# A four-layer graph network: marking the entries without an edge shared by VectorE and GpSimd, and TensorE's turn in another order

**Profiler page.** How to read it: one execution, slowest core, us unless ns; L and a number is a source line. 1 busy time by engine, 2 the same in 40 slices (tenths; PEclk the granted TensorE clock), 3 DMA queues, 4 the chain that set the end, 5 groups by cost and what they waited for, 6 DMA issues and landing times.

```text
span 5175.5 us, 115859 instructions
## 1 busy us (share of the span) xinstructions
PE 4887.0 (94%) x43520; PEld 3969.6 (77%) x43520; DVE 3264.6 (63%) x6560; ACT 2766.9 (53%) x5634; POOL 2639.4 (51%) x2394
## 2 busy tenths in 40 slices
PE   7999999999999999999999999999999999999998
PEld 5777777877778777787777777777787777877777
DVE  5748467484764847658376583765838557385673
ACT  5728356283662826638265382753827547284471
POOL 6438174371843718447183471835618256292651
PEclk9999999999999999999999999999999999999999
DMA  4020030200302002021120201203011030110300
GB/s 115 20 78 22 9 91 18 78 22 15 85 18 78 22 22 78 18 78 30 30 62 18 82 27 39 54 18 84 24 43 50 18 84 24 51 48 10 84 16 9
DMA packets 165509, 229.47 MB, mean 44 GB/s; under 512 B 22576, under 2 KB 123696, under 8 KB 164912
## 3 DMA queue, kind: packets, MB, share of 16 engines
q1 hardware_dynamic: 164912, 221.61, 15.6%
HBM read 104.08 MB, written 16.78 MB: 23 GB/s over the span
## 4 chain that ended last, share of the span: by engine, by line
PE 75%; issue 11%; ACT 6%; DVE 4%; POOL 2%; DVEq 0%; ACTq 0%; POOLq 0%
PE psum L1038 12%; PE psum L1055 8%; PE psum L959 8%; PE psum L958 8%; PE psum L957 8%; PE psum L1019 6%; PE psum L1104 4%; PE psum L1193 4%; PE psum L977 4%; ACT row L599 2%; PE psum L985 2%; PE psum L965 2%; PE psum L1133 2%; PE psum L1119 2%; ACT xn L634 1%
## 5 line engine op out<-in xcount | busy, mean ns | idle before, releaser
L774 DVE CUSTOM_DVE_ANT_0 row<-psum,row,we_neg 128x1024 f32<-128x1024 f32 x1024 | 1303.4, 1275 | 275.1 <-issue 240.0
L599 ACT ACTIVATE row<-row,neg_max 128x1024 f32<-128x1024 f32 x1024 | 1175.3, 1148 | 263.6 <-DVE neg_max L774 245.3
L1038 PEld LDWEIGHTS psum<-ident,row 128*128 128x128 f32 x8192 | 955.3, 143 | 278.6 <-ACT row L599 144.5
L497 POOL COPY row<-adj_sided 128x1024 f32 x1024 | 1042.3, 1042 | 227.2 <-PE psum L1038 203.4
L1038 PE MATMUL psum<-ident,row 128*128 128x128 f32 x8192 | 1115.6, 280 | 39.9 <-ACT row L599 12.8
L441 POOL TENSOR_SCALAR var_e<-mv 128x4 f32<-128x4 f32 x128 | 24.9, 195 | 1653.9 <-DVE mv L812 1653.9
L1019 PE MATMUL psum<-ks,qs 96*128 96x512 f32 x2048 | 749.6, 449 | 60.6 <-DVE neg_max L774 38.6
L784 DVE COPY pT<-psum 128x512 f32<-128x512 f32 x1024 | 702.7, 686 | 36.7 <-PE psum L1038 36.2
L609 ACT ACTIVATE pT<-psum 128x512 f32<-128x512 f32 x1024 | 594.3, 580 | 74.7 <-PE psum L1038 72.3
L1055 PE MATMUL psum<-pT,v_sb 128*32 128x128 f32 x16384 | 553.4, 275 | 59.8 <-issue 58.6
L957 PE MATMUL psum<-z_lo,adjT_hi 128*128 128x256 f32 x2048 | 600.0, 293 | 0.0
(11 more groups left out here) (124 smaller groups left out, 7405.5 us busy)
## 6 DMA issues: line engine op xcount, KB each, us to landing
adj_n<-in_adj_dram SPq DMA_DIRECT2D x64, 1024.0 KB, 7.3
x<-in_x_dram SPq DMA_DIRECT2D x32, 1024.0 KB, 5.5
ks<-k_hi SPq DMA_DIRECT2D x256, 128.0 KB, 2.5
qs<-q_hi SPq DMA_DIRECT2D x512, 64.0 KB, 2.0
ks<-k_lo SPq DMA_DIRECT2D x128, 128.0 KB, 2.5
qs<-q_lo SPq DMA_DIRECT2D x256, 64.0 KB, 2.0
out_dram<-y_out SPq DMA_DIRECT2D x32, 512.0 KB, 3.7
w_raw<-in_L_gnn_W_dram SPq DMA_DIRECT2D x1, 512.0 KB, 9.4
```

Source lines behind the costliest of these rows:

```text
L497: nc.gpsimd.tensor_copy(row[:, n % ROW_SLOTS, :], adj_sided[t % 2][:, bass.ds(shift[h], N)])\
L599: nc.scalar.activation(row[:, u % ROW_SLOTS, :], row[:, u % ROW_SLOTS, :], ACT.Exp, scale=-1.0, bias=neg_max[:, u:u + 1], accum_out=row_su ...
L774: nc.vector.tensor_tensor_reduce(row[:, n % ROW_SLOTS, :], score_pair(n), row[:, n % ROW_SLOTS, :], we_neg[:, n % H:n % H + 1], 3e38, ALU. ...
L1038: last = nc.tensor.transpose(pT_bank(k)[:, i * P:(i + 1) * P], row[:, u % ROW_SLOTS, j * P:(j + 1) * P], ident)
```

**Timings so far.**

| what | before |
|---|---|
| median of 3 runs | 5165.23 us (5161.57 to 5166.37) |
| profiled execution | 5177.28 us, span 5175.5 us |
| TensorE busy, share of the span | 4887.0 us, 94% |
| VectorE busy | 3264.6 us, 63% |
| ScalarE busy | 2766.9 us, 53% |
| GpSimd busy | 2639.4 us, 51% |
| from 440 to 460 us (inside one attention), of 20.00 us | TensorE 19.32, VectorE 17.79, ScalarE 17.96, GpSimd 18.92 |
| GpSimd `below` and `above`, mean of one | 2.379 and 2.381 us |

**Computes.**

```python
scores = jnp.einsum('bhid,bhjd->bhij', q, k) / math.sqrt(HD) + edge_bias   # edge_bias = adj * W_e[h]
scores = jnp.where(adj_mask[:, None], scores, -jnp.inf)
attn = jax.nn.softmax(scores, axis=-1)
out = jnp.einsum('bhij,bhjd->bhid', attn, v)
...
x = _layernorm(x + out @ W_o.T)
# layers 1 to 3: products of adj with (batch, 1024, 256) rows, dense layers, layer norms
```

**Change tried.** In even row tiles VectorE makes the first of the three passes (`mark_no_edge`), in odd ones GpSimd does as before; for the first tile of the next graph VectorE makes it in the last layer. TensorE's turn now holds the scores, then the step of the product with V (one turn later than before), then the transposes. ScalarE's two row sums of the adjacency per row tile, which stood together in the seventh turn of eight, stand in the third and the seventh.

```diff
-    OUT_LAG = LAG + G + len(AV_STEPS)
+    AV_LAG = LAG + G + 1
+    OUT_LAG = AV_LAG + len(AV_STEPS)
...
             def no_edge(b, v, t):
-
+                assert t % 2 == 1
+                if t >= 2:
+
+                    pool.wait_ge(bias_done.sem, bias_done.at(b, H * (t - 1)))
+                pool.sem_inc(pool_passed)
+                nc.gpsimd.tensor_scalar(adj_sided[1][:, N:2 * N], adj_n[v][:, t, :], 0.0, -MASKED, ALU.is_equal,
+                                        ALU.mult).then_inc(no_edge_pool.sem, 1)
+
+            def below(b, v, t):
                 if t % 2 == 0:
                     pool.wait_ge(adj_in[t // 2].sem, adj_in[t // 2].at(b, 16))
...
+                marked = no_edge_pool if t % 2 else no_edge_dve
+                pool.wait_ge(marked.sem, marked.at(b, t // 2 + 1))
...
-                    if h % 2 == 1 and h < H - 1 and t + 1 < NT:
-                        (no_edge, below, above)[h // 2](b, v, t + 1)
+                    if h == 1 and t % 2 == 0:
+                        no_edge(b, v, t + 1)
+                    if h in (3, 5) and t + 1 < NT:
+                        (below if h == 3 else above)(b, v, t + 1)
...
-                    if n % H == H - 2 and n < UNITS:
...
+                    if n % TPH == 2 and n < UNITS:
+
+                        t, half = n // H, n % H // TPH
+                        if t % 2 == 0 and half == 0:
                             act.wait_ge(adj_in[t // 2].sem, adj_in[t // 2].at(b, 16))
...
+            def mark_no_edge(b, v, t):
+                assert t % 2 == 0
+                dve.wait_ge(adj_in[t // 2].sem, adj_in[t // 2].at(b, 16))
+                if t == 0:
+                    dve.wait_ge(xT_ps.sem, xT_ps.at(b, 4))
+                else:
+
+                    dve.wait_ge(bias_done.sem, bias_done.at(b, H * (t - 1)))
+                nc.vector.tensor_scalar(adj_sided[0][:, N:2 * N], adj_n[v][:, t, :], 0.0, -MASKED, ALU.is_equal,
+                                        ALU.mult).then_inc(no_edge_dve.sem, 1)
+
...
+                    if n % (2 * H) == H + 2 and n // H + 1 < NT:
+                        mark_no_edge(b, v, n // H + 1)
                     if LAG <= n < UNITS + LAG:
...
                 for k in range(1, KT * NH, 2):
+                    if has_next and k == KT + 1:
+                        mark_no_edge(b + 1, 1 - v, 0)
...
-                    if LAG <= n < UNITS + LAG:
-                        u = n - LAG
-                        pe.wait_ge(probs.sem, probs.at(b, u + 1))
...
-                    g, step = (n - LAG - G) // G, (n - LAG) % G
+                    g, step = (n - AV_LAG) // G, (n - AV_LAG) % G
                     if 0 <= g < GROUPS and step < len(AV_STEPS):
...
+                    if LAG <= n < UNITS + LAG:
+                        u = n - LAG
+                        pe.wait_ge(probs.sem, probs.at(b, u + 1))
...
```

More of the change, by code:

```diff
@@ L242, in gnn_stack_kernel @@
         bias_done = tally("bias_done", UNITS)
-        sided = tally("sided", 3 * NT)
+        no_edge_dve = tally("no_edge_dve", NT // 2)
+        no_edge_pool = tally("no_edge_pool", NT // 2)
+        sided = tally("sided", 2 * NT)
         din_done = tally("din_done", NT * NH)
@@ L483, in above @@
             def above(b, v, t):
-                pool.wait_ge(sided.sem, sided.at(b, 3 * t + 2))
+                pool.wait_ge(sided.sem, sided.at(b, 2 * t + 1))
                 nc.gpsimd.tensor_tensor(adj_sided[t % 2][:, N:2 * N], adj_n[v][:, t, :], adj_sided[t % 2][:, N:2 * N],
@@ L491, in batch @@
                     if h == 0:
-                        pool.wait_ge(sided.sem, sided.at(b, 3 * t + 3))
+                        pool.wait_ge(sided.sem, sided.at(b, 2 * t + 2))
                     if n >= ROW_SLOTS:
@@ L546, in batch @@
                 if has_next:
-                    for step in (no_edge, below, above):
+                    for step in (below, above):
                         step(b + 1, 1 - v, 0)
@@ L611, in batch @@
                                     .then_inc(pT_act.sem, 1)
-                    if n % H == H - 2 and n < UNITS:
-                        t = n // H
-                        if t % 2 == 0:
+                    if n % TPH == 2 and n < UNITS:
+                        t, half = n // H, n % H // TPH
+                        if t % 2 == 0 and half == 0:
                             act.wait_ge(adj_in[t // 2].sem, adj_in[t // 2].at(b, 16))
[L617 to L621, removed]
+                        if t >= 1 or half == 1:
+                            act.wait_ge(din_done.sem, din_done.at(b, NH * t + half))
+                        nc.scalar.activation(dropped, adj_n[v][:, t, half * HALF:(half + 1) * HALF], ACT.Copy,
+                                             accum_out=d_part[:, 0, t, half:half + 1]).then_inc(din_done.sem, 1)
                     if 0 <= n - UNITS - LAG < EARLY_ADJ:
@@ L943, in _ @@
             project_v(0)
+            mark_no_edge(0, 0, 0)
             dve.wait_ge(weights_in, 16 * WEIGHT_DMAS)
@@ L1066, in batch @@
                         last.then_inc(av.sem, 1)
+                    if LAG <= n < UNITS + LAG:
+                        u = n - LAG
+                        pe.wait_ge(probs.sem, probs.at(b, u + 1))
+                        for k in (2 * u, 2 * u + 1):
+                            if k >= 3 and moved_by("A", k - 3):
+                                pe.wait_ge(pT_act.sem, pT_act.at(b, moves("A", k - 2)))
+                            if k >= 3 and moved_by("D", k - 3):
+                                pe.wait_ge(pT_dve.sem, pT_dve.at(b, moves("D", k - 2)))
+                            for i in range(TPH):
+                                j = k % 2 * TPH + i
+                                last = nc.tensor.transpose(pT_bank(k)[:, i * P:(i + 1) * P],
+                                                           row[:, u % ROW_SLOTS, j * P:(j + 1) * P], ident)
+                            last.then_inc(pT_ps.sem, 1)
+                    if 0 <= n - UNITS - LAG < EARLY_ADJ:
+                        transpose_adj(n - UNITS - LAG)
                 pe.wait_ge(logits.sem, logits.at(b, UNITS))
```

**Forecast.** The prediction took the attention, with four engines nearly full and TensorE stalling once per four units, as the bound. Four units falling from 8.68 to about 8.2 us gave 0.48 x 256, 120 us less: 5045 us, 4985 to 5115 us.

**Outcome.** Change in run time: -1.4%.

The changed kernel takes 5095.1 us (median of 4 runs, 5089.94 to 5102.5) against 5165.8 us before (4 runs beside them): a ratio of 0.9862, with a 95% interval of 0.9845 to 0.988. That is 71 us less; the forecast was 120 us less.

What follows compares the result with a forecast made beforehand.

Steps and rivals of the forecast that it cites:

- Cause of the gain: Attention, TensorE: scores behind a step of the product with V cost 0.84 us per four units; scores ahead can remove it.
- taking a pass off GpSimd would help: Attention: 3.65 us off GpSimd in every second row tile keeps it from becoming the next limit there.
- the forecast had 8.2 us: Attention: expected time of four units after the change, from 8.68 us; 0.48 x 256, 120 us less.
- The price of the pass: VectorE, three turns of a graph: the added pass, estimated at 1.2 us from 1.28 us for as many elements, delays moves.
- The fear that VectorE would hold up moves and logits: Attention: VectorE, with the pass and without idle time, delays others; with 0.1 us more per four units, 5190 us; no chance given.
- GpSimd as the limit of odd row tiles: Attention: odd tiles still cost GpSimd 16.7 us, 8.35 us per four units, which its slots smooth in part.
- The pass for the next graph: VectorE's pass for the next graph falls into idle time; no size given.

**Why the prediction was right in its range and short of its sum.**

The forecast was 5045 us (4985 to 5115); the kernel took 5095.1 us. The time lies in the range, on the side of the smaller gain.

- **Cause of the gain: right, and shown.** The forecast said that TensorE lost up to 0.84 us in every four units because scores stood behind a step of the product with V, so that VectorE, then the exp, then the transposes came late, and that scores ahead of that step would give 0.48 us of it back, 120 us in all. The new order alone, with every pass still on GpSimd, took 5044.9 us against 5166.3 us, a gain of 121 us. Where nothing else held it, a group of four units went from 8.68 to 7.9 us; there VectorE's idle time of up to 0.9 us ahead of its logits was gone, and the transposes waited 0.4 us for the exp in four groups, against 2.2 us before. That 121 us stands beside a forecast of 120 is luck: the forecast took 0.48 us in every group for both parts of the change together, and the order alone gave 0.7 to 0.8 us in free groups and about 0.3 us in those that GpSimd held back.
- **The step that failed: that taking a pass off GpSimd would help.** The forecast said that VectorE's share of the passes keeps GpSimd from becoming the next limit. As placed, it made GpSimd slower: the share alone, with the old order, took 5210.1 us, 44 us more than before, and on top of the new order it cost 56 us (5100.5 against 5044.9 us, kernels that differ in nothing else). GpSimd saved a pass of 3.65 us and stood 3.56 us for VectorE's result instead. GpSimd ran two units ahead of VectorE: in the tile looked at it came at 422.3 us to the work that needs the pass, while VectorE, which has the pass behind the third unit of the row tile, began it at 425.13 us, and until 425.90 us GpSimd did nothing. The lost lead then came back as a wait of VectorE for GpSimd's copy (1.26 us), and as a group of 9.42 us in place of 7.9 us. Four units took 8.44 us on average in that pair of tiles, where the forecast had 8.2 us.
- **Shown by moving it.** With VectorE's pass three units earlier and nothing else changed, GpSimd's wait inside the attention went from 10.6 us to 0.0 in 120 us, and the kernel took 5001.9 us. That is 43 us less than the order alone took, but not all of it is the passes': in the attention, from the first group to the sixteenth, the difference is 23.3 us over the 16 graphs (1906.9 against 1930.2 us), and that has the split sums in it too. The rest lies outside, where the granted clock differed: its mean was 0.983 in the profile of the one and 0.978 in that of the other, and the one run with the early pass at 0.978 took 5020.5 us, against 5041.2 us for the order alone at 0.978. So the late passes cost 56 us. Early ones and the split sums together gain some 20 us on the order at the same clock; what early passes gain by themselves no run shows.
- **The price of the pass: too high in place, about right when early.** The forecast had 1.2 us. It measured 0.69 us as the change placed it, while GpSimd stood still, and 1.23 us where GpSimd was copying. The fear that VectorE would hold up moves and logits didn't carry the loss: with the early pass the groups that hold it took 8.53 us, 0.63 us over the others, three times in a graph, an estimated 30 us in all (0.63 x 48).
- **GpSimd as the limit of odd row tiles: seen.** With the new order alone GpSimd's 16.4 us per row tile alternate as groups of 8.0 and 8.4 us. The forecast's 8.35 us per four units was about the right bound (8.2 us measured) where GpSimd makes the slow pass. In the changed kernel the two groups with that pass on GpSimd took 16.4 us too (399.90 to 416.30 us). With the order alone the bound isn't reached at once in a graph, since the slots hold a lead (7.9 us in the groups from 389 to 421 us of that run).
- **ScalarE's split sums: a small part at most.** The forecast left them out. With the two sums together again the kernel took 5100.5 us, which the interval doesn't tell from 5095.1 us; in the traces the attention took 13 us less with the sums split (1976.5 against 1989.5 us over the 16 graphs).
- **The pass for the next graph: in idle time, as forecast.** Outside the attention the profiled time was the same before and after (3116 us of the span each).

The main cause of the 71 us is the new order of TensorE's turn (-121 us alone); what held it to 71 is GpSimd's wait for the late pass on VectorE (+56 us on top of the order).

The traces bear this out over all 16 graphs. From the first product with V of a graph's first group to that of its sixteenth, TensorE took 2059.6 us before, 1976.5 after, 1930.2 with the order alone, 2095.8 with the passes alone and 1906.9 with the early pass. The differences from before are -83, -129, +36 and -153 us, against medians that moved by -71, -121, +44 and -164 us.

**What to carry to other kernels.**

When work is handed to a second engine, compare when each of the two reaches it, not only how long it takes: an engine that runs ahead of another loses its lead by waiting for it, and a pass of 3.65 us saved can become a wait of 3.56 us. Put the handed-over work at the earliest point where its buffer is free; here that took the kernel from 5095.1 to 5001.9 us. And in the turn of an engine put what another engine is waiting for ahead of the bulk work that nobody waits for yet; here two matmuls, 0.7 us together, ahead of a step of 1.08 us were worth 121 us.

**What the runs showed of the hardware.**

The same pass on VectorE took 0.69 us or 1.23 us. One view of each kernel gives its least, median and greatest time in ns, of the kernel after:

```profile
L770 DVE TENSOR_SCALAR adj_sided<-adj_n x64: 684/687/692, 35.2 to 4872.4; 128x1024 f32<-128x1024 f32 x64
```

and of the kernel with the pass three units earlier:

```profile
L770 DVE TENSOR_SCALAR adj_sided<-adj_n x64: 684/1226/1407, 35.2 to 4770.6; 128x1024 f32<-128x1024 f32 x64
```

While the late pass ran, no instruction of GpSimd did, in any of its 64 cases. The early one starts inside a copy of GpSimd's in 48 of 64, as the timeline of that kernel shows:

```profile
407.79 1.04 POOL L499 COPY row<-adj_sided 128x1024 f32 x1 [0.82 <-PE psum L1081]
408.15 1.23 DVE L770 TENSOR_SCALAR adj_sided<-adj_n 128x1024 f32<-128x1024 f32 x1
```

The copy ends at 408.83 us and the pass at 409.38 us; the pass took 0.54 us more than 0.69 us, when 0.68 us of the copy were left. In all 48 cases the extra time was 0.14 us less than what was left of the copy, which ran from 0.61 to 0.86 us: that is the sum of a wait for the copy's end and the usual 0.69 us, and not of a pass that is slower throughout. The Trainium skill, page "SBUF — State Buffer", section "Who interferes with whom", says that VectorE and GpSimd share a pair of ports, that a tensor_scalar of VectorE can take the pair, and that the one that comes second blocks for the whole instruction of the other. This trace agrees, by 1.23 us beside 0.69 us; which of VectorE's modes was in force no run here shows. The Trainium skill's page "Perfetto Trace Analysis", section "Optimizing Scalar/DVE Operations", warns that handing work between these two engines might not help for this reason. Here the ports were the smaller part: the early pass ran 0.54 us longer beside a copy, and the kernel with it still took less than the order alone; what cost 56 us was the late pass, which took 0.69 us and for which GpSimd stood 3.56 us.

On GpSimd the same pass over the same 1024 elements took 3.65 us, while its copy took 1.04 us and its subtraction of two inputs 2.39 us.
